# Decoder layer on one core: scores of a late and an early tile opened and closed together, and the mixture's weighting and sum on GpSimd

## The edit

The scores of an even (late) and an odd (early) tile are opened together and closed together, at even tiles only. The open takes row quarters 0 and 2 of the late tile and 1 and 3 of the early tile, the close the others. The causal constant is laid out for all four quarters. The transposed probabilities of an early tile go to the columns behind its scores. The mixture's `shared + expert * weight` leaves VectorE's four operations (one for each tile) for two operations of GpSimd over the whole group, placed behind the spreading of the values; VectorE then waits for GpSimd ahead of the statistics of the last norm. One step of the gate's chain on VectorE goes. The order of work in the tile loops of all engines changes with it.

```diff
@@ -528,6 +527,18 @@
                             heads[h * S:h * S + QW, :, :, j, h, 0:DH]).then_inc(v4_ready, 1)
                         pool.wait_ge(v4_ready, g * QB + slot + 1)
 
+            def mixture(g, p):
+
+                pool.wait_ge(bias_ready, g + 1)
+                pool.wait_ge(gate_step, g * 6 + 6)
+                expert = moe_out[p][:, :, D:2 * D]
+                nc.gpsimd.tensor_tensor(expert, expert,
+                                        top_sum[:, :].unsqueeze(2).broadcast_to([P, TG, D]),
+                                        ALU.mult).then_inc(osum_ready, 1)
+                pool.wait_ge(osum_ready, g * 2 + 1)
+                nc.gpsimd.tensor_tensor(moe_out[p][:, :, 0:D], moe_out[p][:, :, 0:D], expert,
+                                        ALU.add).then_inc(osum_ready, 1)
+
             def phase3(s, p):
                 g, q = s + 1, 1 - p
                 if exists(g):
@@ -545,6 +556,8 @@
                                  lambda t: y2[:, t, :], mv_b, negm_b, rstd_b[0])
                 if exists(g):
                     spread_v(g, q)
+                if exists(s - 2):
+                    mixture(s - 2, p)
                 if exists(s - 2):
                     o = s - 2
                     ln_deviation(pool, ln_c, o, mv_c, veps_c, rstd_c)
@@ -721,8 +734,8 @@
             def copy_pT(n, par):
                 act.wait_ge(p_xposed, n + 1)
                 after(act, pv_done, n - 1)
-                flat = pair[par][:, :, :].rearrange("p a c -> p (a c)")
-                nc.scalar.activation(pT[par], flat[:, 0:GW] if n % 2 else flat, ACT.Copy)\
+                turned = pair[par][:, :, HH * QW:] if n % 2 else pair[par][:, :, :]
+                nc.scalar.activation(pT[par].rearrange("p (a c) -> p a c", a=2), turned, ACT.Copy)\
                     .then_inc(pT_ready, 1)
 
             def collect(n, t, p):
@@ -736,35 +749,35 @@
             def phase3(s, p, slots=range(TG)):
                 nxt, prev, q = s + 1, s - 1, 1 - p
                 for t in slots:
+                    if t == 1 and exists(nxt):
+                        copy_k(nxt, q)
+                    if exists(s):
+                        copy_pT(s * TG + t, t % 2)
                     if t == 0 and exists(s - 2):
                         collect((s - 2) * TG + TG - 1, TG - 1, p)
-                    if exists(s):
-                        copy_pT(s * TG + t, t % 2)
-                    if t == 0 and exists(nxt):
-                        copy_y(nxt)
-                    if t == 0 and exists(nxt):
-                        copy_k(nxt, q)
-                    if t == 2 and exists(s - 2):
-                        act.wait_ge(topd_ready, s - 1)
-                        nc.scalar.activation(top_e[:, :, :], top[:, :, :], ACT.Exp)\
-                            .then_inc(tope_ready, 1)
                     if t == 0 and exists(prev):
                         act.wait_ge(xatt_xposed, prev + 1)
                         after(act, xproj_done, prev)
                         nc.scalar.activation(attT[:, :], bank(6), ACT.Copy).then_inc(xattT_ready, 1)
+                    if t == 0 and exists(nxt):
+                        copy_y(nxt)
                     if t == TG - 1 and exists(prev):
                         act.wait_ge(y2_xposed, prev + 1)
                         after(act, moe_done, prev * TG)
                         nc.scalar.activation(y2T[:, :], bank(6), ACT.Copy).then_inc(y2T_ready, 1)
-                    if t == TG - 1 and exists(nxt):
-                        copy_v(nxt, q)
                     if exists(s) if t < TG - 1 else exists(nxt):
                         probabilities(s * TG + t + 1)
+                    if t == 0 and exists(s - 2):
+                        act.wait_ge(topd_ready, s - 1)
+                        nc.scalar.activation(top_e[:, :, :], top[:, :, :], ACT.Exp)\
+                            .then_inc(tope_ready, 1)
+                    if t == 1 and exists(nxt):
+                        copy_q(nxt, q)
+                    if t == 2 and exists(nxt):
+                        copy_v(nxt, q)
                     if t == TG - 1 and exists(prev):
                         for u in range(TG - 1):
                             collect(prev * TG + u, u, q)
-                    if t == 1 and exists(nxt):
-                        copy_q(nxt, q)
 
 
             pipeline(act, phase1, last=NG - 2)
@@ -924,7 +937,9 @@
 
             def shift(n, par):
 
-                dve.wait_ge(s_done, n + 1)
+                dve.wait_ge(s_done, n + 2 if n > 0 and n % 2 == 0 else n + 1)
+                if n % 2:
+                    after(dve, pT_ready, n - 1)
                 width = QW if n % 2 else S
                 scores = pair[par][:, :, 0:HH * width].rearrange("p a (h k) -> p a h k", k=width)
                 nc.vector.tensor_reduce(neg_max[par][:, :].rearrange("p (a h) -> p a h", a=2), scores,
@@ -967,7 +982,7 @@
                     nonlocal step
                     step += 1
                     op.then_inc(gate_step, 1)
-                    dve.wait_ge(gate_step, g * 7 + step)
+                    dve.wait_ge(gate_step, g * 6 + step)
 
                 chain(nc.vector.tensor_reduce(top_z[:, :], top_e[:, :, :], AX.X, ALU.add))
                 chain(nc.vector.reciprocal(top_s[:, :], top_z[:, :]))
@@ -976,20 +991,12 @@
                                               ALU.mult))
                 chain(nc.vector.tensor_reduce(top_z[:, :], top_p[:, :, :], AX.X, ALU.add))
                 chain(nc.vector.reciprocal(top_s[:, :], top_z[:, :]))
-                chain(nc.vector.tensor_tensor(top_w[:, :, :], top_p[:, :, :],
-                                              top_s[:, :].unsqueeze(2).broadcast_to([P, TG, 2]),
-                                              ALU.mult))
-                chain(nc.vector.tensor_reduce(top_sum[:, :], top_w[:, :, :], AX.X, ALU.add))
+                after(dve, osum_ready, g * 2)
+                chain(nc.vector.tensor_tensor(top_sum[:, :], top_z[:, :], top_s[:, :], ALU.mult))
 
             def mixture(g, p):
 
-                dve.wait_ge(bias_ready, g + 1)
-                for t in range(TG):
-                    last = nc.vector.scalar_tensor_tensor(
-                        moe_out[p][:, t, 0:D], moe_out[p][:, t, D:2 * D], top_sum[:, t:t + 1],
-                        moe_out[p][:, t, 0:D], ALU.mult, ALU.add)
-                last.then_inc(osum_ready, 1)
-                dve.wait_ge(osum_ready, g + 1)
+                dve.wait_ge(osum_ready, g * 2 + 2)
                 ln_statistics(dve, ln_c, g, lambda t: moe_out[p][:, t, 0:D], stats_c, mv_c,
                               ln_c.offs, g)
 
@@ -1004,8 +1011,19 @@
             def phase3(s, p, slots=range(TG)):
                 prev, old, q = s - 1, s - 2, 1 - p
                 for t in slots:
-                    if exists(s) if t < TG - 1 else exists(s + 1):
-                        shift(s * TG + t + 1, (t + 1) % 2)
+                    n = s * TG + t
+                    if n == 0:
+                        shift(1, 1)
+                    if t == 0 and exists(old):
+                        dve.wait_ge(moe_ready, (s - 1) * TG)
+                        gate_top(old, p)
+                    if t == 0 and exists(s + 1):
+                        future_keys(s + 1, q)
+                    if t == 0 and exists(s):
+                        after(dve, xatt_xposed, s - 1)
+                        xattend(n, p, t)
+                    if t == 1 and exists(s):
+                        shift(n + 1, 0)
                     if t == 1 and exists(prev):
                         dve.wait_ge(xproj_done, prev + 1)
                         nc.vector.tensor_tensor(X[:, tiles(prev), :], X[:, tiles(prev), :],
@@ -1014,19 +1032,21 @@
                         dve.wait_ge(y1_ready, prev + 1)
                         ln_statistics(dve, ln_b, prev, lambda t: X[:, prev * TG + t, :],
                                       stats_b, mv_b, ln_b.done, prev)
+                    if t == 1 and exists(s):
+                        shift(n + 2, 1)
+                        xattend(n, p, t)
+                    if t == 1 and exists(old):
+                        gate_weights(old)
+                    if t == 2 and exists(s):
+                        xattend(n, p, t)
+                    if t == 3 and exists(s + 1):
+                        shift(n + 1, 0)
+                    if t == 3 and exists(s):
+                        xattend(n, p, t)
+                    if t == 3 and exists(s + 1) and s >= 0:
+                        shift(n + 2, 1)
                     if t == 3 and exists(old):
                         mixture(old, p)
-                    if t == 0 and exists(old):
-                        dve.wait_ge(moe_ready, (s - 1) * TG)
-                        gate_top(old, p)
-                    if t == 0 and exists(s + 1):
-                        future_keys(s + 1, q)
-                    if t == 2 and exists(old):
-                        gate_weights(old)
```

(103 more changed lines are left out.)

## The program it belongs to

```python
x = _layernorm(x + _L0_attn_ref(x, ...))     # linear attention, then a quantised GELU block
x = _layernorm(x + _L0_xattn_ref(x, ctx_1024, mask, WQ, WK, WV, WO))
x = _layernorm(x + _L0_ffn_ref(x, ...))
# x is 128 batches x 64 positions x 128 features, f32

def _L0_xattn_ref(...):                       # 16 heads of 8 features
    scores = jnp.einsum('bhqd,bhkd->bhqk', q, k) / SQRT_DK
    future = jnp.triu(jnp.ones((s, s), jnp.int32), 1)
    m = mask[:, None, :, None] + future[None, None, :, :]
    scores = jnp.where(m != 0, NEG, scores)
    attn = jax.nn.softmax(scores, axis=-1)
    ctx = jnp.einsum('bhqk,bhkd->bqhd', attn, v).reshape(b, s, d)
    return ctx @ WO

def _L0_ffn_ref(...):
    expert_weights, _ = jax.lax.top_k(jax.nn.softmax(xf @ W_gate), K)   # K = 2
    expert_weights = expert_weights / expert_weights.sum(-1, keepdims=True)
    ...   # both weights meet the same W_expert, so their sum scales xf @ W_expert.T
    out = (shared + moe_out + bias).reshape(b, n, d)
```

## Where the time went without the edit

| | before |
|---|---|
| time, median of 3 | 574.67 us (572.77 to 655.31) |
| profiled execution: time / span | 573.05 / 571.3 us |
| TensorE (PE) busy | 514.6 us, 90% |
| VectorE (DVE) busy | 425.5 us, 74% |
| ScalarE (ACT) busy | 358.6 us, 63% |
| GpSimd (POOL) busy | 347.7 us, 61% |
| mean granted clock of TensorE | 0.976 of full speed |

### One profiled run, no edit

The page is one execution under the profiler, slowest core; times in us unless marked ns, Lnnn a source line. Parts: engine busy times, 40 slices in busy tenths (PEclk is TensorE's granted clock), DMA queues, the critical chain, the costliest instruction groups (busy, mean ns, idle before and its releaser), DMA issues.

```text
span 571.3 us, 23478 instructions
## 1 busy us (share of the span) xinstructions
PE 514.6 (90%) x9568; PEld 371.0 (65%) x9568; DVE 425.5 (74%) x1468; ACT 358.6 (63%) x643; POOL 347.7 (61%) x666
## 2 busy tenths in 40 slices
PE   2899999989999999988999999999999999999740
PEld 1677777767777777665666666666666666666530
DVE  2777777656777666565778898889888898889743
ACT  1565656657777778748657765677657666677320
POOL 6666666644577766631556666765776657765463
PEclk9999999999999999999999999999999999999775
DMA  6630000000000000011001011110111011100001
GB/s 165 178 100 2 3 2 3 2 3 1 1 2 1 2 1 2 1 40 27 26 3 48 5 49 50 49 27 26 49 50 47 7 49 49 50 22 3 23 18 37
DMA packets 24731, 17.47 MB, mean 31 GB/s; under 512 B 2096, under 2 KB 22448, under 8 KB 24624
## 3 DMA queue, kind: packets, MB, share of 16 engines
q1 hardware_dynamic: 24192, 15.90, 9.8%
q10 hardware_dynamic: 432, 0.07, 0.1%
HBM read 11.77 MB, written 4.19 MB: 28 GB/s over the span
## 4 chain that ended last, share of the span: by engine, by line
PE 74%; ACT 9%; DVE 7%; issue 7%; POOL 3%; DMA 1%; DVEq 0%; POOLq 0%; ACTq 0%
PE pair L1196 10%; PE pair L1160 9%; PE pair L1056 8%; PE pair L1242 7%; PE pair L1210 6%; PE pair L1051 6%; PE pair L1279 4%; PE pair L1270 3%; PE pair L1128 3%; ACT v L706 3%; PE pair L1298 3%; PE pair L1290 2%; PE pair L1228 2%; PE pair L1325 2%; ACT gel L718 2%
## 5 line engine op out<-in xcount | busy, mean ns | idle before, releaser
L725 ACT ACTIVATE gel<-pair 128x1024 f32<-128x1024 f32 x64 | 51.9, 810 | 63.0 <-PE pair L1242 63.0
L718 ACT ACTIVATE gel<-gel,row_scale 128x512 f32<-128x512 f32 x96 | 66.1, 720 | 33.1 <-DVE gel L943 20.7
L1210 PE MATMUL pair<-k_exp,qT 32*32 32x128 f32 (+1 forms) x2048 | 68.5, 327 | 0.2 <-PE pair L1210 0.2
L1196 PEld LDWEIGHTS pair<-w,gel 128*128 128x128 f32 x512 | 60.4, 192 | 8.0 <-issue 5.7
L1196 PE MATMUL pair<-w,gel 128*128 128x128 f32 x512 | 62.5, 276 | 1.0 <-ACT gel L651 1.0
L930 DVE TENSOR_REDUCE neg_max<-pair 128x16 f32<-128x1024 f32 x64 | 60.8, 950 | 1.6 <-PE pair L1210 1.3
L1160 PE MATMUL pair<-hT,w 128*128 128x512 f32 x128 | 58.2, 595 | 1.3 <-ACT lev L646 1.3
L1242 PE MATMUL pair<-ident,gel 128*128 128x128 f32 x384 | 56.1, 282 | 2.4 <-ACT gel L718 2.4
L526 POOL COPY v<-v 32x256 f32<-32x256 f32 x64 | 26.6, 416 | 51.3 <-ACT v L706 48.3
L1242 PEld LDWEIGHTS pair<-ident,gel 128*128 128x128 f32 x384 | 42.2, 141 | 21.1 <-issue 15.3
L514 POOL TENSOR_SCALAR k_exp<-k_sb,quad_mask 128x512 f32<-128x512 f32 x64 | 43.0, 687 | 6.0 <-issue 3.6
(11 more groups left out here) (127 smaller groups left out, 1231.4 us busy)
## 6 DMA issues: line engine op xcount, KB each, us to landing
X<-in_x SPq DMA_DIRECT2D x16, 256.0 KB, 3.0
cT<-in_ctx SPq DMA_DIRECT2D x16, 256.0 KB, 3.8
out_rows<-X SPq DMA_DIRECT2D x16, 256.0 KB, 2.5
mask_rows<-in_mask_early SPq DMA_DIRECT2D x16, 128.0 KB, 3.8
w<-in_L_attn_w SPq DMA_DIRECT2D x2, 256.0 KB, 3.4
w_kv<-in_L_attn_wk SPq DMA_DIRECT2D x1, 64.0 KB, 3.0
w_q<-in_L_attn_wq ACTq DMA_DIRECT2D x1, 64.0 KB, 2.6
w_kv<-in_L_attn_wv SPq DMA_DIRECT2D x1, 64.0 KB, 2.9
```

The lines of the kernel that those rows point to most:

```text
L718: nc.scalar.activation(part, part, ACT.Exp, scale=row_scale[:, n:n + 1])\
L725: nc.scalar.activation(pT[par], flat[:, 0:GW] if n % 2 else flat, ACT.Copy)\
L1196: last = nc.tensor.matmul(bank(6 + q)[:, P * t:P * (t + 1)], gel[:, q, f, P * t:P * (t + 1)], w_2[:, f, :], start=(f == 0), stop=(f == NF ...
L1210: last = nc.tensor.matmul(pair[t % 2][b * QW:(b + 1) * QW, quad // 2, heads], qT[p][rows, batch + first:batch + first + QW], k_exp[p][rows ...
```

## Expected

The prediction took GpSimd's in-order loop as the new limit, about 17.6 us a group: 9 us off 13 full groups, about 2 us off each of the first two and the last, less 1 us of tail, giving 560 us (545 to 572).

## Timing with the edit

Run time stayed within half a per cent, down by 0.48%.

| | before | after |
|---|---|---|
| time, median | 572.70 us (570.91 to 655.31, 20 runs) | 570.63 us (565.93 to 573.81, 20 runs) |
| profiled execution: time / span | 573.05 / 571.3 us | 568.15 / 566.4 us |
| TensorE busy | 514.6 us | 495.2 us |
| VectorE busy | 425.5 us | 398.7 us |
| GpSimd busy | 347.7 us | 382.6 us |

The ratio of the times is 0.9952, with a 95% interval of 0.9936 to 0.9967: half a per cent faster, where about 2.5% was forecast (560 us from 574.67). The time itself lies just inside the range that was given, 545 to 572 us, but the change is a fifth of the forecast one. Executions over 1.5% above the fastest of the same kernel are called slow; every ratio here is of the others, while a median and a range take in all. TensorE lost 19.4 us of work and VectorE 26.8 us; the median fell by 2.1 us.

The account below looks back on a forecast made before the run.

Parts of the forecast that it names:

- the sum: Whole kernel: gains of the full, first and last groups less the longer tail, 14 us less, giving 560 us.
- 9 us for 13 full groups: Phase 3, full groups: period falls from 18.26 to about 17.6 us, 0.7 us on each of 13.
- 2 us each for the first two groups and the last: Ends of phase 3: these groups have less GpSimd work and gain about 2 us each.
- a longer tail: End of the kernel: the tail lengthens by about 1 us.
- The forecast period of 17.6 us: Phase 3, a group of four tiles: GpSimd becomes the limit and sets a period of about 17.6 us.
- about 0.85 us off a pair: TensorE's scores: early tile's open and close, 0.42 us each, run beside the late tile's; 1.7 us a group.
- GpSimd's loop of one group at 17.6 us: GpSimd, in order: 12.05 us busy, 2.6 more, about 1 us of gaps, 1.96 us awaiting statistics.
- the weighting: GpSimd's two added mixture operations over 128x512, each like the bias addition's 1.29 us, 2.6 us together.
- the gaps: Small gaps between GpSimd's operations in a group, about 1 us.
- TensorE and VectorE alone would allow 16 us: Phase 3 group: without GpSimd's limit a period near 16 us; VectorE falls to about 14.3 us.
- The chance of the other side: Whole kernel: slower by over 2% was given 0.06.
- The rival named in the forecast: VectorE blocks on GpSimd's sum before the next group's first shift; period near 18.8 us, 578 us; no separate chance given.

Follow-up runs that it names:

- Two kernels with the same padded loop: Changed kernel plus useless TensorE records, 1,024 a group; only the start's semaphore increments differ: 145 (ends between dense runs) 587.63 us, 14 (ends within) ratio 1.0657.
- the padded kernel: Changed kernel with useless TensorE records, 1,024 a group, and 14 semaphore increments at the start; four executions 606.73 to 626.02 us, ratio 1.0657 to the kernel before.

## Afterwards

### Why the prediction was wrong

**Outcome and main cause.** 560 us was forecast (545 to 572) and the median went from 572.7 to 570.6 us, a ratio of 0.9952: inside the range, but a fifth of the change. The step that failed is the sum, which had no term for TensorE's supply of instructions. TensorE's program arrives in 16 KB packets, one for 256 of its records (its matmuls, weight loads and semaphore instructions). Putting the scores of two tiles together makes TensorE work off some of these blocks in 1.8 us, where the shortest block of phase 3 had taken 2.57 us, and it then stands still until 1.2 to 1.7 us after the next packet has landed. Such pauses (over 0.5 us, always at the same place in the count of 256) rose from 2 (1.5 us) to 12 (15.4 us) in phase 3. Two kernels with the same padded loop, whose blocks end at different points of it, measured the cost: with 24 pauses of 29.6 us the profiled execution took 606.7 us, with 2 pauses of 1.3 us 587.8 us, though TensorE's first matmul starts 13.9 us later in the second. Over 13 groups the first was 29.1 us longer for 24.5 us more pause; the rest goes with four stretches of 3.4 us at half clock that only the first had. That pauses at the blocks' ends cost time is measured; that the blocks run out because they are used up too fast is read from the traces, and two of the twelve pauses don't fit it, as their packet started late.

**Where the forecast's sum and the kernel part.** The sum was 9 us for 13 full groups, 2 us each for the first two groups and the last, less 1 us for a longer tail: 14 us. The two profiled executions differ by 4.9 us. Taken by the spreading of keys on GpSimd, the 13 full periods gave 9.55 us (18.46 to 17.73 us each), so the 9 us came true; but what lies ahead of them, where 4 us less was forecast, took 4.9 us more (the third spreading starts at 276.25 us, against 271.35 us). The split depends on the event that one goes by, as the order of work changed too: by the mixture's matmuls on TensorE the 13 periods gave 7.9 us and the start lost 3.9 us, by ScalarE's copy of the attention's output they gave 7.1 us and the tail lost 2.5 us. By each of them the start and the tail together lost 2 to 5 us, where 5 us less was forecast.

**Luck in the 9 us.** The forecast period of 17.6 us is near the mean of 17.73 us because two errors cancel. Five of the 13 periods have no pause of over 0.6 us and take 16.88 to 16.93 us, 0.7 us less than forecast; eight have pauses, 12.4 us in all, and take 18.24 us on average. Eight times 1.33 us is 10.6 us that the pauses cost in these groups, an estimate from the groups that had none. Without it the time would be about 558 us (from the profiled execution) to 560 us (from the median). That this meets the forecast of 560 us is chance as well.

**The scores' own work.** The forecast took about 0.85 us off a pair, because the early tile's matmuls run on row quarters that the late tile leaves free. This nearly held. Opening and closing both tiles takes 0.85 and 0.59 us in the group from 435.60 us after the change, in place of four stretches of 0.77, 0.44, 0.60 and 0.37 us before, so 0.74 us less. TensorE's busy time fell by 19.4 us. The Trainium skill, "TensorE: Matmul & The Clock Gate", section "The mechanism", states that tiles on different row groups of the array overlap; the trace agrees, with 32 records of scores in 0.70 us where 16 had taken 0.61 us.

**GpSimd as the next limit.** The forecast had GpSimd's loop of one group at 17.6 us and named it as the limit. In the group from 435.60 to 452.50 us it is busy 14.16 of 16.90 us and waits for others only 1.9 us, ahead of the last norm:

```profile
POOL veps_c L304 <- issue: 1.9, 1, 1.9
POOL xn L326 <- POOL negm_b L321: 0.2, 1, 0.2
POOL X L326 <- POOL negm_c L321: 0.2, 1, 0.2
```

So in a group without a pause GpSimd looks like the limit, as forecast, but sized 0.7 us too long: the weighting took 1.04 us, not 1.29 us, and the gaps were smaller. The forecast also said that TensorE and VectorE alone would allow 16 us. In that same group TensorE is busy 16.29 us, and with the mixture back on VectorE the groups without pauses took 17.2 us and the kernel 575.5 us, though GpSimd idled 65.6 us in 12 groups. The limits of the engines lie close together, and which chain would bind at what period without the pauses isn't settled. Moving VectorE's subtraction for the early tile ahead of the second norm's statistics changed nothing for the better (572.1 us) and made GpSimd wait up to 0.86 us for the second norm's statistics.

**The first groups.** The forecast had the first two groups gain 2 us each, as GpSimd has less work there. They lost: the mixture's matmuls at the end of the second group start at 287.20 us, against 283.31 us before. Pauses of 1.04 us (at 273.7 us) and 2.25 us (at 284.8 us) add up to 3.3 us, which would be most of these 3.9 us; how much of them lay on the path there was not tested. The first group by itself cost nothing: ScalarE's copy of its attention output starts at 270.65 us, against 270.97 us before.

**The chance of the other side.** The rival named in the forecast, VectorE blocked on GpSimd's sum, did not come about: VectorE waited 1.3 us for it in all from 300 to 520 us. In the tail it did wait, 7.7 us more from 520 to 560 us.

**Fetching the blocks.** The Trainium skill, "Runtime: NRT & Kernel Launch", section "Instruction fetch mechanics", states that an engine's instructions come in blocks of 256 (16 KiB), which the sequencer fetches by its own DMA queue while it executes, and that crossing a block's end is mostly hidden. The packets' size and number in the trace agree. The cost does not stay hidden here: it was up to 2.25 us at one end, and 15.4 us in phase 3. The measurement decides.

### What to carry to other kernels

When small matmuls are packed to run side by side, count the instructions as well as the time: here a stretch of about 290 records, which takes 2.2 us where nothing stops it, ran out of instructions, and work saved in a stretch came back as a pause within it. Look for matmul rows with a wait called "issue" (the profile shows nothing that ended it) inside an unbroken run, number TensorE's records, and see whether the pauses share one place in the count of 256. Two kernels that differ only in where the blocks end measure the cost directly, and a spread in the periods of equal groups (16.9 to 19.4 us here) is the first sign.

### What the runs showed of the hardware

- The record behind a pause starts 1.2 to 1.7 us after the 16 KB packet ahead of it landed, in all twelve cases of the kernel after, and in the 24 of the padded kernel whose blocks end within the runs of scores and values. The packet itself took 0.9 to 1.4 us.
- A weight load of 128 columns costs more than four of 32 on separate column quarters. The late tile's weighing with the same 128 columns took 1.96 us in 8 matmuls (16 records) and 0.78 us in 32 matmuls (64 records), at full clock both. The kernel with the first form took 612.9 us in place of 570.6 us, also at a lower mean granted clock, 0.916 against 0.968.
- A run of 145 semaphore increments at TensorE's start moved its first matmul from 9.3 to 23.1 us; 14 of them left it at 9.2 us.
- After the pause of 1.63 us at 460.3 us the granted clock fell to half, 1.2 GHz, for 3.4 us, and the group took 19.39 us. After the longer pause of 2.25 us at 284.8 us it did not fall. The windows of the kernel after show it; the last number but two is the granted clock:

```profile
460.30:462.00 1.70, 1.66 (x38) 1.24 (x37) 0.76 (x1) 0.38 (x1) 1.49 (x4) 0.87 0.00 0
462.00:465.00 3.00, 3.00 (x46) 2.26 (x45) 2.90 (x7) 2.48 (x5) 2.01 (x2) 0.50 0.03 8
465.00:471.90 6.90, 6.90 (x176) 5.30 (x175) 4.80 (x20) 4.55 (x11) 3.33 (x8) 1.00 0.03 8
```
